# The preparation stage of a decoder layer: a buffer for every weight group, rank weights in 768-byte pieces, the layer norm in separate steps

## The diff under test

Every weight group has its own buffers for w_kc_q, W_qr and Wq, and SyncE issues the loads of all four groups with no wait between them; x's normed rows and W_kr lie in a buffer that is used later. W_qr is loaded by group, and a partition takes three neighbouring rows of a head in one piece of 3 x 64 floats (768 bytes) where it was pieces of 64 floats; the transposes of w_kc_q accordingly read every third column. ScalarE, not VectorE, empties kcqT. The layer norm's statistics, root and scaling are separate steps, and the order of the steps is new. The tables and the first keys are loaded in `prepare`, and GpSimd rotates the first keys there (`rotary_keys` holds what was in `cross_attention`).

```diff
         x = sb("x", [P, NT, D])
-        xn = sb("xn", [P, 2, D])
+        xn = sh.ctx_tile[:, 0:H // 2].rearrange("p h t -> p (h t)").rearrange("p (n d) -> p n d", d=D)
         ln = LayerNorm(nc, ctx, "p_ln")
-        kcq = sb("kcq", [P, 2, HG, DCQ])
+        kcq = sb("kcq", [P, NG, HG, DCQ])
         kcqT = sb("kcqT", [P, 2, DCQ // P, HG, P])
-        wq = sb("wq", [P, 2, HG, D])
-        wqr = sb("wqr", [P, DCQ // P, H, R])
+        wq = sb("wq", [P, NG, HG, D])
+        QC = DCQ // P
+        wqr = sb("wqr", [P, H, QC, R])
         m2 = sb("m2", [P, 2, HG, R])
-        wkr = sb("wkr", [P, H, R])
+        wkr = sh.ctx_tile[:, H // 2:].rearrange("p h t -> p (h t)").rearrange("p (h r) -> p h r", r=R)
         last = sb("last", [B, DC])
...
-        def group(g):
-            return [("m2", g), ("m1", g, 0), ("m1", g, 1)] + [("kcqT", g + 1, q) for q in range(DCQ // P)]
-
-        steps = [("kcqT", 0, q) for q in range(DCQ // P)] + group(0) + [("xT", 0), ("xT", 1)] + group(1) + [("xT", 2), ("xT", 3)]
-        steps += group(2) + [("krT", 0), ("krT", 1), ("xT", 4), ("m2", NG - 1), ("xT", 5), ("xT", 6), ("xT", 7), ("lastT",)]
-        steps += [("m1", NG - 1, 0), ("m1", NG - 1, 1)]
-        job = {s: n for n, s in enumerate(steps)}
+        def keyless(g):
+            return [("kcqT", g, q) for q in range(QC)]
+
+        def turns(*tiles):
+            return [("xT", t) for t in tiles]
+
+        def merged(g):
+            return [("m1", g, 0), ("m1", g, 1)]
+
+        steps = keyless(0) + [("m2", 0), ("spread", 0)] + keyless(1) + [("root", 0), ("scale", 0)] + merged(0) + [("m2", 1)] + turns(0, 1)
+        steps += [("spread", 1)] + merged(1) + keyless(2) + [("root", 1)] + turns(2, 3) + [("scale", 1), ("m2", 2)] + turns(4, 5)
+        steps += keyless(3) + merged(2) + [("m2", 3)] + turns(6, 7) + [("krT", 0), ("krT", 1), ("lastT",)] + merged(3)
+        job = numbered(steps, ("kcqT", "m2", "m1", "xT", "krT", "lastT"))
...
+                wqr_d = A["W_qr"].rearrange("(g h) (q c) r -> g q h (c r)", h=HG, c=QC)
+
+                def load_group(g):
+                    sp.dma_start(kcq[:, g], kcq_d[g]).then_inc(kcq_in[g], 16)
+                    sp.dma_start(wqr[:, g * HG:(g + 1) * HG].rearrange("q h c r -> q h (c r)"), wqr_d[g]).then_inc(wqr_in[g], 16)
+                    sp.dma_start(wq[:, g], wq_d[g]).then_inc(wq_in[g], 16)
+
+                load_group(0)
                 sp.dma_start(x[:, 0:NT // 2], x_d[:, 0:NT // 2]).then_inc(x_in[0], 16)
-                sp.dma_start(wq[:, 0], wq_d[0]).then_inc(wq_in[0], 16)
-                sp.dma_start(kcq[:, 1], kcq_d[1]).then_inc(kcq_in[1], 16)
+                load_group(1)
                 sp.dma_start(x[:, NT // 2:], x_d[:, NT // 2:]).then_inc(x_in[1], 16)
-                sp.dma_start(wq[:, 1], wq_d[1]).then_inc(wq_in[1], 16)
+                load_group(2)
                 sp.dma_start(last[:, :], A["ctx"][:, L - 1, :]).then_inc(last_in, 16)
                 sp.dma_start(last_cos[:, :], A["last_cos"]).then_inc(last_in, 16)
                 sp.dma_start(last_sin[:, :], A["last_sin"]).then_inc(last_in, 16)
-                sp.dma_start(wkr[:, :, :], A["W_kr"].rearrange("h c r -> c h r")).then_inc(wkr_in, 16)
-                for g in range(2, NG):
-
-                    sp.wait_ge(ready, job["kcqT", g - 2, 2] + 1)
-                    sp.dma_start(kcq[:, g % 2], kcq_d[g]).then_inc(kcq_in[g % 2], 16)
-                    sp.wait_ge(ready, job["m1", g - 2, 1] + 1)
-                    sp.dma_start(wq[:, g % 2], wq_d[g]).then_inc(wq_in[g % 2], 16)
+                sp.dma_start(wkr, A["W_kr"].rearrange("h c r -> c h r")).then_inc(wkr_in, 16)
+                sh.load_tables(sp)
+                sh.load_keys(sp, 0, 0)
+                load_group(3)
+                sh.load_keys(sp, 0, 1)
 
                 sp.wait_ge(last_cut, 2)
                 for part, rows in enumerate((last_hi, last_lo)):
                     sp.dma_start(sh.last_dram[part], rows[:, :].bitcast(F32)).then_inc(last_out, 16)
                 sp.wait_ge(last_out, 32)
 
+            @block.gpsimd
+            def _(pool):
+                pool.wait_ge(sh.table_in, 32)
+                for part in range(3):
+                    sh.rope(pool, 0, 0, part)
+
...
+                    if s[0] == "root":
+                        ln.take_root(act, *bounds(s[1]))
+                    n = job.get(s)
+                    if s[0] == "kcqT":
+                        _, g, q = s
+                        act.wait_ge(ready, n + 1)
+                        nc.scalar.copy(kcqT[:, g % 2, q].rearrange("p h k -> p (h k)"), ring[n % NB][:, :]).then_inc(kcqT_done, 1)
...
-                def norm_range(t0, t1):
-                    dve.wait_ge(x_in[t0 // (NT // 2)], 16)
-                    for t in range(t0, t1):
-                        ln.statistics(x[:, t], t)
-                    ln.variance(dve, t0, t1)
-                    ln.power(dve, t0, t1)
-
                 def norm(t):
                     if t >= 2:
                         dve.wait_ge(ready, job["xT", t - 2] + 1)
                     ln.apply(t, xn[:, t % 2], x[:, t]).then_inc(xn_done, 1)
...
-                    if s == ("xT", NT - 1):
+                    if s == ("m2", NG - 1):
                         rotate_last()
+                    if s[0] == "spread":
+                        dve.wait_ge(x_in[s[1]], 16)
+                        for t in range(*bounds(s[1])):
+                            ln.statistics(x[:, t], t)
+                        ln.variance(dve, *bounds(s[1]))
+                    elif s[0] == "scale":
+                        ln.power(dve, *bounds(s[1]))
+                        if s[1] == 0:
+                            norm(0)
+                            norm(1)
+                        else:
+                            norm(4)
+                            norm(5)
+                    if s not in by_dve:
+                        continue
                     n = job[s]
                     bank = ring[n % NB]
                     if s in split:
...
-                    if s[0] == "kcqT":
-                        _, g, q = s
-                        nc.vector.tensor_copy(kcqT[:, g % 2, q].rearrange("p h k -> p (h k)"), bank[:, :]).then_inc(free, 1)
-                    elif s[0] == "m2":
+                    if s[0] == "m2":
                         g = s[1]
                         nc.vector.tensor_copy(m2[:, g % 2].rearrange("p h r -> p (h r)"), bank[:, 0:HG * R]).then_inc(free, 1)
-                        if g == 0:
-                            norm_range(0, NT // 2)
-                            norm(0)
-                            norm(1)
-                        elif g == 1:
-                            norm_range(NT // 2, NT)
...
-                        if s[1] + 2 < NT:
+                        if s[1] + 2 < NT and s[1] not in (2, 3):
                             norm(s[1] + 2)
...
                         _, g, q = s
-                        pe.wait_ge(kcq_in[g % 2], 16 * (g // 2 + 1))
+                        pe.wait_ge(kcq_in[g], 16)
                         for h in range(HG):
-                            mm = nc.tensor.transpose(bank[:, h * P:(h + 1) * P], kcq[:, g % 2, h, q * P:(q + 1) * P], sh.ident[:, :])
+                            mm = nc.tensor.transpose(bank[:, h * P:(h + 1) * P], kcq[:, g, h, q::QC], sh.ident[:, :])
...
-                        pe.wait_ge(wqr_in, 48)
-                        pe.wait_ge(free, job["kcqT", g, 2] + 1)
+                        pe.wait_ge(wqr_in[g], 16)
+                        pe.wait_ge(kcqT_done, QC * (g + 1))
...
-                        pe.wait_ge(wq_in[g % 2], 16 * (g // 2 + 1))
-                        pe.wait_ge(free, job["m2", g] + 1)
+                        pe.wait_ge(wq_in[g], 16)
+                        pe.wait_ge(free, by_dve["m2", g] + 1)
...
+def rotary_keys(nc, A, sh, ctx):
...
+    def load_keys(sp, i, k):
+        for b in range(BT):
+            sp.dma_start(raw[:, k, b], kv_d[2 * i + k, :, b]).then_inc(raw_in[k], 16)
+
+    def rope(pool, i, k, part):
+        n = 2 * i + k
+        flat = rot[:, n % 2].rearrange("p b c d -> p b (c d)")
+        if part == 0:
+            pool.wait_ge(raw_in[k], 16 * BT * (i + 1))
+            cb = cos[:, :, :].rearrange("p c d -> p (c d)").unsqueeze(1).to_broadcast([P, BT, LC * DC])
+            nc.gpsimd.tensor_tensor(flat, raw[:, k].rearrange("p b c d -> p b (c d)"), cb, ALU.mult).then_inc(raw_free, 1)
+        elif part == 1:
+            for a in range(2):
+                to, of = slice(64 * a, 64 * a + 64), slice(64 - 64 * a, 128 - 64 * a)
+                sb_ = sin[:, :, to].unsqueeze(1).to_broadcast([P, BT, LC, 64])
+                nc.gpsimd.tensor_tensor(half[:, :, :, to], raw[:, k, :, :, of], sb_, ALU.mult).then_inc(raw_free, 1)
+        else:
+            pool.wait_ge(raw_free, 3 * n + 3)
+            nc.gpsimd.tensor_tensor(flat, flat, half[:, :].rearrange("p b c d -> p b (c d)"), ALU.add).then_inc(rot_done, 1)
+
```

(103 more changed lines are left out.)

## The computation

```python
q_hk = (hidden_q @ Wq.T).reshape(b, s, H, K)          # hidden_q = layernorm(x); H=16, K=128, D=512
q_big = jnp.einsum('bshk,hkq->bshq', q_hk, w_kc_q)    # q: 384
kv_rope = kv_c * cos[None] + _rotate_half(kv_c) * sin[None]
q_r = jnp.einsum('bshq,hqr->bhsr', q_big, W_qr)       # r: 64
k_r = jnp.einsum('bld,hdr->bhlr', kv_rope, W_kr)
scores = jnp.einsum('bhsr,bhlr->bhsl', q_r, k_r)
attn = jax.nn.softmax(scores, axis=-1)
ctx_c = jnp.einsum('bhsl,bld->bhsd', attn, kv_rope)
...
```

## Baseline

| what | value |
|---|---|
| time, median of 3 runs (lowest to highest) | 1164.26 us (1163.58 to 1168.89) |
| profiled execution: its time, its span | 1167.38 us, 1165.6 us |
| busy share of the span: PE, DVE, ACT, POOL | 90%, 53%, 34%, 29% |
| TensorE's first product in `prepare`, which waited for w_kc_q | 6.19 us |
| its first product in `cross_attention` | 68.13 us |
| W_qr, median time from issue to landing of three loads of 512 KB | 7.3 us |

### Its profile

One profiled execution on the slowest core, in us unless ns is written; L12 is line 12 of the kernel. 1 busy time (PEld: TensorE's weight loads), 2 busy tenths in 40 slices (PEclk: granted clock), 3 DMA queues, 4 the chain that ended last, 5 costly groups with the idle time before them and its releaser, 6 DMA issues. The chain is left out here.

```text
span 1165.6 us, 15972 instructions
## 1 busy us (share of the span) xinstructions
PE 1051.4 (90%) x5907; PEld 880.1 (76%) x5908; DVE 621.4 (53%) x1067; ACT 396.4 (34%) x753; POOL 337.6 (29%) x258
## 2 busy tenths in 40 slices
PE   6889999999589996999999998737999999999996
PEld 6878888887458875878777786736888888888884
DVE  3627777777473325264655646462255554566261
ACT  0227666666341103021111211312154343445240
POOL 0048666664210000000000000324234553556251
PEclk9879999999989995999999999657999999999998
DMA  9320020200473204011111000764046563576200
GB/s 289 112 66 19 39 74 38 75 37 38 140 269 129 74 0 151 13 37 46 37 46 37 1 1 1 266 220 135 30 142 210 186 232 94 205 240 209 100 27 18
DMA packets 67844, 119.00 MB, mean 102 GB/s; under 512 B 13128, under 2 KB 24168, under 8 KB 65745
## 3 DMA queue, kind: packets, MB, share of 16 engines
q1 hardware_dynamic: 61872, 103.61, 26.3%
q0 software_dynamic: 4880, 12.59, 3.4%
q10 hardware_dynamic: 1040, 2.10, 0.5%
HBM read 103.83 MB, written 17.86 MB: 104 GB/s over the span
## 5 line engine op out<-in xcount | busy, mean ns | idle before, releaser
L64 PE MATMUL f_up<-f_w_hi,f_xT_lo 128*128 128x512 f32 x320 | 130.1, 407 | 1.4 <-DVE f_xT_lo L59 1.4
L66 PE MATMUL f_up<-f_w_hi,f_xT_hi 128*128 128x512 f32 x320 | 126.4, 395 | 0.0
L65 PE MATMUL f_up<-f_w_lo,f_xT_hi 128*128 128x512 f32 x320 | 126.2, 394 | 0.0
L1197 POOL TENSOR_TENSOR f_w_lo<-f_raw,f_w_hi 128x2048 fp32r<-128x2048 f32 x19 | 101.6, 5366 | 57.8 <-ACT f_w_hi L1295 57.8
L1295 ACT CAST f_w_hi<-f_raw 128x2048 fp32r<-128x2048 f32 x48 | 91.8, 1916 | 35.4 <-PE f_up L66 18.4
L1197 DVE TENSOR_TENSOR f_w_lo<-f_raw,f_w_hi 128x1024 fp32r<-128x1024 f32 (+1 forms) x57 | 99.8, 1781 | 3.1 <-issue 2.0
L920 POOL COPY s_v<-s_v_all 128x1024 f32<-128x1024 f32 x4 | 4.2, 1042 | 321.6 <-PE s_ring L66 321.6
L59 DVE TENSOR_TENSOR f_hT_lo<-f_hT,f_hT_hi 128x512 fp32r<-128x512 f32 x40 | 27.7, 692 | 89.7 <-ACT f_hT_hi L1309 89.7
L560 ACT ACTIVATE x_attn<-x_score,x_negmax 128x257 f32<-128x257 f32 x128 | 59.0, 474 | 42.8 <-DVE x_negmax L589 42.8
L64 PEld LDWEIGHTS f_up<-f_w_hi,f_xT_lo 128*128 128x128 f32 x320 | 61.2, 191 | 13.4 <-DVE f_xT_lo L59 1.8
L66 PEld LDWEIGHTS f_up<-f_w_hi,f_xT_hi 128*128 128x128 f32 x320 | 60.9, 190 | 13.4
(11 more groups left out here) (288 smaller groups left out, 2616.4 us busy)
## 6 DMA issues: line engine op xcount, KB each, us to landing
f_raw<-in_w SPq DMA_DIRECT2D x32, 1024.0 KB, 5.1
f_raw<-in_ffn_wo SPq DMA_DIRECT2D x16, 1024.0 KB, 7.3
ctx_out<-ctx_tile SPq DMA_DIRECT2D x8, 1024.0 KB, 4.1
o_raw<-ctx_out SPq DMA_DIRECT2D x8, 1024.0 KB, 4.9
p_wq<-in_Wq SPq DMA_DIRECT2D x4, 1024.0 KB, 7.8
x_raw<-in_ctx SPq DMA_DIRECT2D x32, 128.0 KB, 2.6
o_wo<-in_Wo SPq DMA_DIRECT2D x4, 1024.0 KB, 9.9
s_wq<-in_wq SPq DMA_DIRECT2D x4, 1024.0 KB, 5.6
```

The lines of the kernel that those rows point to most:

```text
L64: nc.tensor.matmul(out, lhs_lo, rhs_hi, start=first, stop=False)
L65: nc.tensor.matmul(out, lhs_hi, rhs_lo, start=False, stop=False)
L66: return nc.tensor.matmul(out, lhs_hi, rhs_hi, start=False, stop=last)
L1197: return engine.tensor_tensor(w_lo[:, p, at], raw[:, p, at], w_hi[:, p, at].bitcast(F32), ALU.subtract)
```

## On the chip

Faster: a run takes 1.7% less time than it did.

The changed kernel takes 1147.12 us (median of four runs, 1142.94 to 1148.41) against 1166.37 us of the kernel before, run beside it: a ratio of 0.9832, 95% interval 0.9804 to 0.986, so 16 to 23 us less. The two profiled executions span 1165.6 us and 1141.2 us, 24.4 us apart. The table says where that lies, by three landmarks of the two traces.

The account below looks back on a forecast made before the run. TensorE was taken to bound the kernel where the change acts. The stage ends at 6.2 + 37.6 + 12 + 4 = 60 us instead of 68; with the 2.7 us wait, about 11 us reach the end: 1153 us, range 1145 to 1160.

Parts of the forecast that it names:

- 8 us from the stage: In `prepare`, up to the next stage's first product: the stage ends at 60 us instead of 68, a gain of 8.
- 2.7 us from a wait behind it: In the next stage: rotating the first keys ahead of it takes away TensorE's wait of 2.7 us for them.
- first product: Start of TensorE's work in `prepare`, entered in the sum as 6.2 us.
- work at the fast pace: TensorE's products in `prepare`: four groups 32.4 us, xT and krT 5.2 more, 37.6 us; the change adds no product.
- slow rows: TensorE's busy time in `prepare` beyond work at the faster pace: 13.6 us, expected to shrink little, to 12 us.
- gaps: TensorE's idle time in `prepare`, with the stage's end: 4 us instead of 10.8, as most evictions lie behind other products.
- W_qr's wait: TensorE's largest gap in `prepare`, 4.23 us: removed, since group 0's quarter of W_qr comes early and in larger pieces.
- The rotation ahead of the stage: First keys rotated before the next stage: removes TensorE's 2.7 us wait; extra GpSimd and ScalarE work falls where both stand idle.
- The other side: `prepare` at 1.2 GHz throughout, slower transposes: 37.6 us doubles to 75, kernel about 1179 us; chance of over 0.5% slower 0.03.

## Afterwards

### Why the prediction was right, and where its sizes were off

The forecast was 1153 us, 1145 to 1160, by 8 us from the stage and 2.7 us from a wait behind it. The measured 1147.12 us lies inside, 2 us above the lower end, and the direction is right; but the gain up to the first score is 17.8 us where the forecast had 11. The forecast's sum for the start of the next stage was 6.2 + 37.6 + 12 + 4 = 60 us: first product, work at the fast pace, slow rows, gaps. Measured in the same terms it is 6.30 + 37.6 + 5.1 + 5.68 = 54.65 us. The time fell into the range by its width; one term of the sum was 7 us too high.

**The main cause: the new order of the steps.** Put into the kernel that already had the new W_qr load, the order and the separate steps of the layer norm alone moved the start of the next stage from 65.27 to 56.20 us, and the ratio of the time to the kernel before from 0.9979 (0.9953 to 1.0005) to 0.9915 (0.9885 to 0.9946). TensorE's busy time in the stage fell from 51.44 to 44.49 us, and most of that lies in two rows: the first m1 took 3.97 us instead of 7.06, the last 3.79 instead of 7.09. Of the 13.5 us by which the stage ends earlier in all, this is the largest single part when the parts are added in this order. The other parts move the end by 2.9 us (W_qr's load), 2.3 (buffers) and 3.5 (ScalarE's evictions), and the moved rotation takes 4.3 us back. The buffers' 2.3 us were there before the first load that they could bring forward, so the last two are better taken as one, 5.9 us, some 5.5 of them by the rows' lengths from a wait of 2.10 us for VectorE's kcqT and the slow rows behind it, which are gone with ScalarE's evictions. The order was not tried apart from the separate steps, nor taken out of the finished change.

The order puts other products between a step and the one that needs its result: waits of 0.61 us behind three of the m2, and of 1.51 and 0.74 us ahead of the last m1, are gone with it. It also puts the transposes of group 1 directly behind the first m2, and the pace rose behind these transposes in nearly every kernel: at 28.4 us before, at 25.7 with W_qr's load alone, at 17.3 in the changed kernel, at 23.3 when W_qr came late. That the transposes bring the rise about is not shown: in one kernel the first m2 was fast before them, and in one execution that stayed slow 12 and 16 transposes passed without a rise.

**The start and the work.** The forecast took 6.2 us for the first product, which came at 6.30. Its 37.6 us of work at the fast pace are a sum of row lengths, and a row runs a little into the next: in the kernel without the moved rotation the rows add up to 42.74 us where TensorE was busy for 40.57. So the 37.6 us are some 2 us too many, and the slow rows, taken as busy time less 37.6, some 2 us too few, before and after alike.

**The slow rows: the step that was mis-sized.** The forecast said that they would "shrink little, to 12 us". They fell from 13.6 us to 5.1 (42.67 us busy less 37.6); by the rows' own lengths it was from 15.0 to 7.1. The forecast gave no reason why the slow rows should stay, and the two that it named show the miss: the last m1 fell from 7.09 us to 3.79, while the first m2 stayed at 5.35. The Trainium skill, page TensorE: Matmul & The Clock Gate, section What's actually happening, says that the throttled state is the default and that activity releases it. The changed kernel's trace fits that: its rows are slow from the first product up to 17.3 us, and fast from there to the wait of 2.93 us. Another execution does not: with the rotation started later, TensorE stayed at granted 0.50 from 37.91 to 64.89 us while busy for 25.31 of 26.98. Nor is it shown what makes the pace fall. Rows were slow behind waits of 2.10, 2.76 and 2.93 us (granted 0.51 behind the last), but fast behind one of 2.08 us in the kernel with the order and the buffers, and behind one of 2.69 us in the kernel without the moved rotation.

**The gaps.** Forecast 4 us, measured 5.68. In the kernel without the moved rotation they are 3.2 (43.77 less 40.57), so the order and the evictions did better than forecast and the rotation spoiled it.

**W_qr's wait.** The forecast of a gain from it was right, but alone it is small: 2.9 us at the end of the stage, and a ratio of 0.9979 in the time, with an interval up to 1.0005. With the new order it is worth more: the changed kernel with W_qr's old load starts the next stage 9.0 us later, as much as the order gains when it is added, since the loads behind W_qr come later too (2.15 us of wait for w_kc_q) and the rotation then falls on other steps of VectorE (TensorE waits 5.67 us for VectorE instead of 2.93). So the parts depend on each other. Pieces of 768 bytes and the load by group were not tried apart from each other.

**The rotation ahead of the stage: the step that failed.** The forecast said that GpSimd's extra work "falls where both stand idle". GpSimd was idle, but VectorE was not: two scalings that take 1.00 us took 4.11 while GpSimd ran, and TensorE waited 2.93 us for them. With the rotation put back the stage ends 4.3 us earlier, and with the rotation merely started later the scalings take 1.00 us too. In return the move shortens the next stage up to its first score by 2.9 us, nearly all of it the wait of 2.7 us that the forecast counted. At the first score 1.4 us are lost; in the time no difference can be told (a ratio of 0.9832 with the move, 0.9846 without). The ends of the rows show that VectorE waits for whole operations of GpSimd: a scaling of 1.63 us ended at 41.53 us, GpSimd's operation at 41.24, and in the kernel with W_qr's old load an operation on four elements ended at 39.63, GpSimd's at 39.61. VectorE's splits, which read PSUM, kept their 0.69 us beside the same GpSimd work. The Trainium skill, page SBUF — State Buffer, section Who interferes with whom, says that VectorE in a two-port mode and GpSimd shut each other out for a whole instruction, and that a VectorE instruction with two inputs from SBUF contends with a GpSimd instruction that reads SBUF. The trace agrees: the longest scaling took 2.71 us instead of 0.54, beside GpSimd operations of 2.33 us and of 2.85 for two. In which mode the scalings ran no run shows.

**The other side.** The forecast's way to a slower kernel was that transposes of every third column run slower and TensorE stays at 1.2 GHz for the whole stage. The transposes run slower by little: 1.59 us for a group at the fast pace where plain columns took 1.48, and 2.81 against 2.79 at the slow pace. A stage at 1.2 GHz from 33 us on did occur once, in one of five executions of the kernel with the later rotation, which took 14 to 16 us more than the other four.

**The buffers**, which the change puts first, are the part with the least to show: in the old order no product waited for a later group's load, and in the new one the wait that went with them is 0.46 us, which a longer wait for VectorE took back.

### What to carry to other kernels

A short wait of TensorE can cost twice, once for itself and once for slow rows behind it (here behind waits of 2.10, 2.76 and 2.93 us, though not behind every wait of that length), so when the busy time of a stage is well above its work at the fast pace, look for the waits in front of the slow rows and order the steps so that other products fill them. When work is moved to an idle engine, check also what runs slower beside it: GpSimd was free here, and VectorE paid. To know which part of a change of many parts counts, add them one at a time and read a landmark in the trace; in the end-to-end time single parts of 3 us are hardly told from the spread. Check as well whether the landmark had moved before the part could act, as it had for the buffers.

### What the runs showed of the hardware that was not expected

The granted clock of the first rows is 1.00 in the record, 6.30 to 17.33 us included, while m2 takes 5.35 us there and 2.86 later; the pace is better read from the lengths of equal rows. The point at which the pace rises is not fixed: in one execution the first m2 at 9.82 us was already fast, in another kernel, with the same TensorE instructions up to there, it was slow; and one execution stayed slow from 33 to 71 us. Why the pace rose behind the transposes and not during the products of m2 and m1 is not explained by these runs. And GpSimd's work held up VectorE's smallest operations as well: 1.08 us for four elements per partition where 0.16 is usual, up to 0.02 us behind the end of GpSimd's operation.
